# A state-space scan divided between TensorE and VectorE, fed from arrays stored in its row order

## The edit

In `scan_inputs_phase`, ScalarE now makes the fp32r high part of `xn`, GpSimd subtracts it for the low part, and GpSimd does the same for `bd`. The two stores per buffer become eight, so that the arrays `xn_d` and `bd_d` lie in memory as 128 rows, which are the contraction rows of the scan: 32 rows for each group of 8 batches, 4 parts each. In `scan_phase`, a half chunk of x is one load that TensorE reads as it lies, `bd` is loaded whole, and nothing is split any more. The products for u contract over 64 rows, with the groups of the upper and the lower 64 rows in turn, and add into the same banks as before. Groups 0 and 1 are decayed by TensorE: ScalarE writes the decay on a diagonal (`diag`, 8 steps ahead), and two float32 matmuls add decay times state on top of u; VectorE clips them straight from the bank. Groups 2 and 3 stay with VectorE as before, with their own clip. The outputs of the four groups go to four strips of 32 rows, and they are issued one step late, behind the next step's `grow`; every 4 steps y is copied, turned by two transposes and added. The first and the last chunk stand outside the loops.

In the cut diff below, most of the scan's removed lines and unchanged block headers are left out; the removed ones are in the listing above.

```diff
+        xn_high, xn_low = ([sb(f"{n}{s}", [S, EB, DI], f32r) for s in range(NS)] for n in ("xn_high", "xn_low"))
+        bd_high, bd_low = ([sb(f"{n}{s}", [S, EB, N_STATE], dt) for s in range(NS)] for n, dt in (("bd_high", f32r), ("bd_low", f32)))
...
+                def scan_rows(rows_d, i, s, part):
+
+                    return rows_d[bass.ds(i * 32 + (part * 8 + s * EB), EB), :, :].rearrange("b t c -> t b c")
+
...
+                        sp.wait_ge(xn_high_ok[s], n)
+                        for part in (0, 1):
+                            sp.dma_start(scan_rows(K["xn_d"], i, s, part), xn_high[s][:, :, :].bitcast(f32)).then_inc(xn_sent[s], 16)
+                        sp.wait_ge(xn_low_ok[s], n)
+                        for part in (2, 3):
+                            sp.dma_start(scan_rows(K["xn_d"], i, s, part), xn_low[s][:, :, :].bitcast(f32)).then_inc(xn_sent[s], 16)
...
-                        sp.wait_ge(bd_ok[s], n)
-                        sp.dma_start(K["bd_d"][bass.ds(first, EB), :, :].rearrange("b t s -> t b s"), bd[s][:, :, :]).then_inc(bd_sent[s], 16)
...
+                def send_bd(i, pair):
+                    for s in pair:
+                        sp.wait_ge(bd_low_ok[s], i + 1)
+                        for part in range(4):
+                            half = bd_low[s][:, :, :] if part % 2 else bd_high[s][:, :, :].bitcast(f32)
+                            sp.dma_start(scan_rows(K["bd_d"], i, s, part), half).then_inc(bd_sent[s], 16)
...
+                send(0, EARLY)
+                with sp.Fori(1, TURNS) as i:
+                    send_bd(i - 1, EARLY)
+                    send(i - 1, LATE)
+                    send_bd(i - 1, LATE)
                     send(i, EARLY)
-                    send(i, LATE)
+                send_bd(TURNS - 1, EARLY)
+                send(TURNS - 1, LATE)
+                send_bd(TURNS - 1, LATE)
...
+                        pool.wait_ge(xn_sent[s], 64 * n)
+                        pool.wait_ge(xn_high_ok[s], n)
+                        pool.tensor_tensor(xn_low[s][:, :, :], xn[s][:, :, :], xn_high[s][:, :, :].bitcast(f32), ALU.subtract).then_inc(xn_low_ok[s], 1)
...
+                def split_bd(n, pair):
+                    for s in pair:
+                        pool.wait_ge(bd_ok[s], n)
+                        pool.wait_ge(bd_sent[s], 64 * n)
+                        pool.sem_inc(bd_go[s], 1)
+                        pool.tensor_copy(bd_high[s][:, :, :], bd[s][:, :, :]).then_inc(bd_high_ok[s], 1)
+                    for s in pair:
+                        pool.wait_ge(bd_high_ok[s], n)
+                        pool.tensor_tensor(bd_low[s][:, :, :], bd[s][:, :, :], bd_high[s][:, :, :].bitcast(f32), ALU.subtract).then_inc(bd_low_ok[s], 1)
...
+                second(1, EARLY)
+                power(1, EARLY)
+                with pool.Fori(1, TURNS) as i:
+                    second(i, LATE)
+                    split_bd(i, EARLY)
+                    power(i, LATE)
                     second(i + 1, EARLY)
-                    second(i + 1, LATE)
+                    split_bd(i, LATE)
+                    power(i + 1, EARLY)
+                second(TURNS, LATE)
+                split_bd(TURNS, EARLY)
+                power(TURNS, LATE)
+                split_bd(TURNS, LATE)
...
+                        act.wait_ge(xn_sent[s], 64 * n)
+                        act.wait_ge(xn_ok[s], n)
+                        act.activation(xn_high[s][:, :, :], xn[s][:, :, :], ACT.Copy).then_inc(xn_high_ok[s], 1)
...
-                        dve.wait_ge(xn_sent[s], 16 * n)
+                        if needs_free(n):
+                            dve.wait_ge(xn_low_ok[s], n - 1)
...
+    QUART = 4
+    DIAGS = 8
+    ON_PE = 2
+    PARTS = 4
+    ROWS = PARTS * BG
+    WIDE = QUART * BG
...
-        PARTS = 4
...
-        x_in = [sb(f"x_in{k}", [PARTS * B, HALF, DI]) for k in range(2)]
...
-        bd_diag = [sb(f"bd_diag{k}", [PARTS * B, HALF, B, N_STATE], f32r) for k in range(2)]
...
+        x_part = [sb(f"x_part{k}", [128, HALF, DI]) for k in range(2)]
+        bd_all = sb("bd_all", [128, S, N_STATE])
+        bd_diag = [sb(f"bd_diag{k}", [128, HALF, 2 * BG, N_STATE], f32r) for k in range(2)]
+        c_diag = [sb(f"c_diag{k}", [128, QUART, G, HALF // QUART, WIDE]) for k in range(2)]
+        diag = sb("diag", [128, DIAGS, ON_PE, 128])
...
+        grown = sb("grown", [128, G - ON_PE, DI])
+        y_tok = sb("y_tok", [128, DI])
+        y_new = [sb(f"y_new{k}", [128, NH, 128]) for k in range(2)]
...
+        def bank(j, g):
+            return 2 * (j % 2) + g // 2
...
+        def load_x(sp, k, at):
+            sp.dma_start(x_part[k][:, :, :], K["xn_d"][:, bass.ds(at, HALF), :]).then_inc(x_loaded[k], 16)
...
+                sp.dma_start(bd_all[:, 0:STEPS, :], K["bd_d"][:, 0:STEPS, :]).then_inc(bd_loaded, 16)
+                load_x(sp, 0, 0)
                 sp.dma_start(decay[:, :, :], K["ad_d"].rearrange("(g b) s t -> (b s) g t", g=G)).then_inc(resident_in, 16)
                 sp.dma_start(c_all[:, :, :], K["c_d"].rearrange("(g b) s t -> (b s) g t", g=G)).then_inc(resident_in, 16)
+                load_x(sp, 1, HALF)
+                sp.dma_start(bd_all[:, STEPS:S, :], K["bd_d"][:, STEPS:S, :]).then_inc(bd_loaded, 16)
...
-                        sp.wait_ge(bd_low_ok[k], 2 * c)
-                        sp.wait_ge(x_parts[k], c)
-                        sp.sem_inc(load_go, 1)
-                        load(sp, k, c * STEPS + k * HALF)
+                        sp.wait_ge(u_done[k], c)
+                        load_x(sp, k, c * STEPS + k * HALF)
...
+                def spread_bd(c, k):
+                    for tt in range(HALF):
+                        pool.tensor_tensor(bd_diag[k][:, tt, :, :],
+                                           bd_all[:, bass.ds(c * STEPS + (k * HALF + tt), 1), :].to_broadcast([128, 2 * BG, N_STATE]),
+                                           same_batch[:, :, :].rearrange("p g b -> p (g b)").unsqueeze(2).to_broadcast([128, 2 * BG, N_STATE]),
+                                           ALU.mult).then_inc(bd_ok[k], 1)
+                def spread_c(c, k):
+                    now = c_all[:, :, bass.ds(c * STEPS + k * HALF, HALF)].rearrange("p g (q t) -> p g q t", t=QUART)
+                    for t in range(QUART):
+                        ins = pool.tensor_tensor(c_diag[k][:, t, :, :, t * BG:(t + 1) * BG],
+                                                 now[:, :, :, t].unsqueeze(3).to_broadcast([128, G, HALF // QUART, BG]),
+                                                 own[:, :].unsqueeze(1).unsqueeze(1).to_broadcast([128, G, HALF // QUART, BG]), ALU.mult)
+                    ins.then_inc(c_ok[k], 1)
+                    pool.tensor_copy(decay_now[k][:, :, :], decay[:, :, bass.ds(c * STEPS + k * HALF, HALF)]).then_inc(decay_ok[k], 1)
+                def add(c, i):
+                    pool.wait_ge(y_stored, c * (STEPS // QUART) + (i + 1))
                     for h in range(NH):
+                        into = xnT[:, h, :].rearrange("p (g b t) -> p g b t", g=G, b=BG)[:, :, :, bass.ds(c * STEPS + i * QUART, QUART)]
+                        ins = pool.tensor_tensor(into, into, y_new[i % 2][:, h, :].rearrange("p (g t b) -> p g b t", g=G, t=QUART), ALU.add)
                     ins.then_inc(y_added, 1)
+                def half(c, k, first=False, last=False):
+                    if not (first and k == 0):
+                        add(c + (k - 1), (2 * k - 1) % 4)
+                    add(c, 2 * k)
+                    if not last:
+                        pool.wait_ge(u_done[k], c + 1)
+                        spread_bd(c + 1, k)
+                        pool.wait_ge(y_raw, c * STEPS + (RING + (k + 1) * HALF))
+                        spread_c(c + 1, k)
+                pool.wait_ge(bd_loaded, 16)
                 for k in range(2):
+                    spread_bd(0, k)
+                    spread_c(0, k)
+                pool.wait_ge(bd_loaded, 32)
+                for k in range(2):
+                    half(0, k, first=True)
+                with pool.Fori(1, CHUNKS - 1) as c:
                     for k in range(2):
+                        half(c, k)
                 for k in range(2):
+                    half(CHUNKS - 1, k, last=True)
+                add(CHUNKS - 1, 3)
+                pool.wait_ge(y_added, CHUNKS * (STEPS // QUART))
...
                 def inputs(c, j):
                     k, tt = j // HALF, j % HALF
                     if tt == 0:
+                        pe.wait_ge(x_loaded[k], LOADED * (c + 1))
+                    pe.wait_ge(bd_ok[k], c * HALF + (tt + 1))
+                    for g in (0, 2, 1, 3):
+                        rows, own_batches = slice(g // 2 * 2 * ROWS, (g // 2 + 1) * 2 * ROWS), slice(g % 2 * BG, (g % 2 + 1) * BG)
+                        mm = pe.matmul(PS[:, bank(j, g), (g % 2) * DI:(g % 2 + 1) * DI], bd_diag[k][rows, tt, own_batches, :].rearrange("p b s -> p (b s)"),
```

(191 more changed lines are left out.)

113 lines of the change are left out of this document (16 added, 97 removed).

## The program it belongs to

```
# per batch b, state s (16), channel i (256), for t = 0 .. 127:
u[b, s, i]     = bd[b, t, s] * xn[b, t, i]
state[b, s, i] = min(max(ad[b, s, t] * state[b, s, i] + u[b, s, i], -10), 10)
y[b, t, i]     = sum over s of c[b, s, t] * state[b, s, i]
out[b, t, i]   = y[b, t, i] + D[i] * xn[b, t, i]
```

## Baseline

| what | value |
|---|---|
| measured time, median | 1784.91 us |
| profiled execution, own time | 1784.11 us |
| its span in the trace | 1782.4 us |
| mean granted TensorE clock | 0.907 |
| TensorE matmul busy | 1403.7 us (79%) |
| VectorE busy | 1255.6 us (70%) |
| GpSimd busy | 802.4 us (45%) |
| ScalarE busy | 714.4 us (40%) |
| first and last start of the scan's multiply-add (L1856) | 1132.1 and 1483.0 us |
| inputs of the scan, roughly | 920 to 1110 us |

### Profiler output for the unedited kernel

How to read it: one execution, slowest core, us unless ns; L and a number is a source line. 1 busy time by engine, 2 the same in 40 slices (tenths; PEclk the granted TensorE clock), 3 DMA queues, 4 the chain that set the end, 5 groups by cost and what they waited for, 6 DMA issues and landing times. The chain is left out here.

```text
span 1782.4 us, 31470 instructions
## 1 busy us (share of the span) xinstructions
PE 1403.7 (79%) x9608; PEld 1020.0 (57%) x9608; DVE 1255.6 (70%) x3241; ACT 714.4 (40%) x2355; POOL 802.4 (45%) x937
## 2 busy tenths in 40 slices
PE   4786877868767899999966673599999997884995
PEld 3665666656535666666644442355555555663774
DVE  3877877878646688888836774688988984443554
ACT  1443434434346678777732332211111111432442
POOL 0442424423311122222113344799999971474663
PEclk9998999989979999999986766799999997897998
DMA  5000000000099960000001013222222203011334
GB/s 175 1 0 0 0 0 0 0 0 0 6 223 206 205 104 0 0 0 0 0 11 29 29 30 90 51 51 50 50 50 50 50 0 98 25 46 52 93 85 155
DMA packets 113858, 89.88 MB, mean 50 GB/s; under 512 B 15078, under 2 KB 105066, under 8 KB 111490
## 3 DMA queue, kind: packets, MB, share of 16 engines
q1 hardware_dynamic: 109250, 80.61, 20.6%
q0 software_dynamic: 4544, 8.47, 1.5%
HBM read 43.63 MB, written 46.33 MB: 50 GB/s over the span
## 5 line engine op out<-in xcount | busy, mean ns | idle before, releaser
L1775 PE MATMUL PS<-x3T,c_diag 128*64 128x256 f32 x1024 | 249.5, 387 | 0.0
L1856 DVE SCALAR_TENSOR_TENSOR grown<-x3T,decay_now,PS 128x256 f32<-128x256 f32 x512 | 211.9, 476 | 40.6 <-PE PS L1760 31.1
L428 POOL TENSOR_TENSOR scored<-lifted,is_type 128x512 f32<-128x512 f32 x64 | 81.5, 1273 | 300.5 <-ACT lifted L362 300.5
L1775 PEld LDWEIGHTS PS<-x3T,c_diag 128*64 128x64 f32 x1024 | 130.5, 137 | 78.3 <-issue 1.2
L1689 POOL TENSOR_TENSOR bd_diag<-bd_part,same_batch 128x512 fp32r<-128x512 f32 x128 | 157.0, 1261 | 1.3
L939 ACT ACTIVATE weight<-PS,head_nmax 128x128 f32<-128x128 f32 x512 | 145.2, 385 | 17.1 <-DVE head_nmax L1072 17.1
L1760 PE MATMUL PS<-x_part,bd_diag 128*128 128x256 f32 x512 | 95.2, 309 | 36.5 <-POOL bd_diag L1689 35.6
L369 ACT ACTIVATE prob<-logit,neg_max 128x128 f32<-128x128 f32 x128 | 50.0, 392 | 174.5 <-DVE neg_max L482 174.5
L303 PE MATMUL PS<-ident,ac 128*128 128x128 f32 x512 | 72.3, 292 | 58.3 <-ACT v_tok L354 58.3
L1807 ACT ACTIVATE x_part<-x_in 128x2048 fp32r<-128x2048 f32 x16 | 30.6, 1911 | 214.6 <-PE PS L1760 194.9
L1760 PEld LDWEIGHTS PS<-x_part,bd_diag 128*128 128x128 f32 x512 | 69.4, 191 | 80.3 <-issue 58.5
(11 more groups left out here) (340 smaller groups left out, 3627.8 us busy)
## 6 DMA issues: line engine op xcount, KB each, us to landing
rows_d<-no_row SPq DMA_DIRECT2D x7, 3640.0 KB, 43.0
x_in<-xn_d SPq DMA_DIRECT2D x64, 256.0 KB, 4.0
xnT<-rows_d SPq DMA_DIRECT2D x78, 65.0 KB, 1.9
xn_d<-xn SPq DMA_DIRECT2D x16, 256.0 KB, 2.2
gateT<-y_d SPq DMA_DIRECT2D x16, 256.0 KB, 5.1
rows_d<-no_row SPq DMA_DIRECT2D x1, 3705.0 KB, 43.2
xT<-in_xT SPq DMA_DIRECT2D x1, 2048.0 KB, 9.6
mask<-in_mask SPq DMA_DIRECT2D x1, 2048.0 KB, 18.2
```

The lines of the kernel that those rows point to most:

```text
L428: pool.tensor_tensor(scored[s][:, :, 0:2, :], lifted[s][:, :, :, :], is_type[s][:, :, 0:2, :], ALU.mult)\
L1775: mm = pe.matmul(PS[0:WIDE, 4 + 2 * k + g // 2, (g % 2) * DI:(g % 2 + 1) * DI], c_diag[k][:, at:at + WIDE], state[j % RING][:, g, :], star ...
L1856: ins = dve.scalar_tensor_tensor(out=grown[:, g, :], in0=state[(j - 1) % RING][:, g, :], scalar=decay_now[k][:, g, tt:tt + 1], in1=PS[:, 2 ...
```

## A guess before measuring

The prediction took TensorE, GpSimd and VectorE, nearly full at once, to bound the scan's step. From 1785 us it took 64 for the loop and 10 for its start, added 8 for the inputs phase: 1719 us, range 1678 to 1755 us.

## Timing with the edit

New time over old: 0.9645, so faster.

The changed kernel takes 1720.69 us (median of 4, 1718.29 to 1726.15) against 1785.13 us for the kernel before in the same series. The ratio is 0.9645, 95% interval [0.9628, 0.9662]: 3.5% faster. The prediction was 1719 us.

A forecast was written before the change was run, and what follows sets the result against it.

The forecast's parts named there:

- three engines were nearly full: In the scan, of 100 us TensorE is busy 94.0, GpSimd 95.3, VectorE 89.2; a gain needs all three lighter.
- the strips would overlap: In the scan, outputs in four strips of 32 columns run side by side: 0.49 us a step instead of 1.95 us.
- the slower outcome: Scan strips do not overlap, outputs stay at 1.95 us, TensorE's step is 3.4 us: about 1870 us; chance of slower 0.07.
- the step at 2.25 us: One step of the scan's loop falls from 2.75 to 2.25 us, saving 0.5 us x 128 = 64 us.
- the wait between decay and clip: Decay and clip wait for each other across the scan's step, estimated at 0.3 us a step.
- VectorE's own step: In the scan, two multiply-adds at 0.41 us plus clips, with a second clip and a PSUM source: 1.9 us.
- TensorE's three groups: In each scan step, decays 0.97 us, inputs 0.37 us, outputs 0.49 us; with 0.14 us for turning, 1.97 us.
- The two small terms: Outside the scan's steps: about 10 us saved at the loop's start, 8 us possibly lost in the inputs phase.
- The start of the loop: Ahead of the scan's loop, the first splits and most of the first spread go, saving about 10 us.
- The inputs phase: Added work on ScalarE, GpSimd and queues, not full there; four times the stores and in-order GpSimd may cost 8 us.

## Review

### Why the prediction was right

The main cause: the scan's step, 2.76 us in the kernel before, was held by VectorE and TensorE at once, and the change shortened both, to 2.21 us. VectorE lost half of its decay multiply-adds (212 us of busy time became 112 us) to TensorE; TensorE paid 143 us for them out of what it won on the outputs, whose four groups now run at once in strips of 32 rows (249.5 us busy became 82.7 us). The loop shrank by 69.8 us and the kernel by 64 us, to 0.9645 of the time before.

- The prediction said that three engines were nearly full, so all had to be relieved. The runs bear this out for two of them. The kernel before took 1789 us in the series of the experiments; with the decays given back to VectorE the changed kernel took 1776 us, with full-width outputs 1875 us, and with both undone, so that only the layout, the output order and the relief of GpSimd were left, 1787 us. GpSimd, the fullest of the three by busy time (95 us of 100), was not what held the step: at 43 us of 100, with the other two about as full as before, the loop was only 9.8 us shorter. It may have become the bound at the new step, since its old 21 us for eight steps (95% of 8 x 2.76 us) exceed eight steps of 2.21 us; no run tried that.
- It said that the strips would overlap, by an attention stage whose 32-column matmuls took 0.035 us of busy time a record. They do: the outputs of a step take 0.57 us from their start to the next group's, against 0.49 us forecast and 1.82 us at full width. The Trainium skill, "TensorEngine Tiling (Array Packing)", section Key Properties, says that different tiles can run in parallel, and that a change of the tiling mode drains the engine. The trace agrees with the first by these two times. For the second it shows a price at most: the decays take 1.06 us where the strips follow and 0.97 us, as forecast, where full-width outputs follow, and the three groups of a step sum to 2.06 us, where 1.83 us was forecast from the busy time of a record.
- It put the slower outcome at about 1870 us, if the strips failed to overlap, from a step 0.65 us longer (83 us in the loop). With full-width outputs in place of the strips the kernel measured 1875 us, but by another sum: its loop lost 73.5 us, and 15 us were lost ahead of the loop. That the totals agree so well is luck.
- It put the step at 2.25 us: TensorE 1.97 us with 0.3 us for the wait between decay and clip (together 2.27 us), VectorE 1.9 us. The mean is 2.21 us, but it is made up otherwise. VectorE's own step was nearly right: 1.97 us from clip to clip where it does not wait for TensorE. The wait of 0.3 us did not come, since the clip of 0.69 us runs beside 1.00 us of outputs and inputs. TensorE's three groups take 2.06 us instead of 1.83 us and hold a plain step; the rest is in the steps that turn the outputs, up to 2.67 us; in every eighth step TensorE also waits 0.44 us for its own input products. So the reserve of 0.3 us covered other costs than the one it was named for, by about the right amount, and that is luck too.
- The two small terms were mis-sized, in opposite directions. The start of the loop was to save 10 us and saved 17 us: from the start of the scan's phase to the first multiply-add it is 32.3 us before and 15.2 us after. The inputs phase was to lose 8 us and lost 22 us: 12 us from its first matmul to its last computing instruction, and 10 us more until the next phase could start, in which one in-order queue issued the last turn's 20 stores, 0.4 to 0.75 us apiece, while nothing computed. The prediction counted the added stores as shared load on engines and queues that had room, and overlooked that what is left in an in-order queue at the end of a phase counts in full. This is read from the traces (the three kernels of the experiments, which share this phase, have the same 14.2 us of idle time); no run took the stores away, and what made the other 12 us stays open. Against the forecast the start saved 7 us more, the inputs phase lost 14 us more and the loop saved 6 us more; these errors nearly cancel, so the total, 1719 us forecast and 1720.69 us measured, was closer than its parts by luck.

### What to carry to other kernels

When two engines share a serial step about equally, cost them both after the change: moving work from one to the other is a loss by itself (here 83 us with full-width outputs) until the receiver has been freed, and freeing the receiver alone is nearly worth nothing (4 us). A third engine at 95% is not the bound by that number; see who waits for it. And when stores are multiplied, count those still queued when the phase's last result is ready, times the queue's issue time (here 20 stores in 11.5 us).

### What the runs showed of the hardware

The clip from PSUM takes as long as one of twice the size from SBUF: 0.69 us (median) for 512 float32 columns from PSUM, 0.42 us for 512 from SBUF, 0.695 us for 1024 from SBUF. The Trainium skill, "VectorE: DVE Perf Modes", section Why PSUM operands drop a tier, says that a PSUM operand holds a float32 operation at the single rate; these three times agree.

VectorE's work on SBUF can stand still while GpSimd writes there. Ahead of the loop VectorE multiplies `xnT` in two equal instructions, and GpSimd's clear of the wide weights runs beside the first. Before the change the clear took 3.66 us, after it 1.84 us, and 7.81 us in the changed kernel with all decays back on VectorE and full-width outputs. The two multiplies in these three runs, in this order (shortest, median and longest in ns):

```profile
L1667 DVE TENSOR_SCALAR xnT<-xnT,skip x2: 2334/3490/4645, 1101.8 to 1106.4; 128x4096 f32<-128x4096 f32 x2
```

```profile
L1726 DVE TENSOR_SCALAR xnT<-xnT,skip x2: 2334/2775/3216, 1125.5 to 1128.6; 128x4096 f32<-128x4096 f32 x2
```

```profile
L1724 DVE TENSOR_SCALAR xnT<-xnT,skip x2: 2334/5779/9224, 1130.6 to 1139.7; 128x4096 f32<-128x4096 f32 x2
```

The second multiply takes 2.33 us each time. The first takes 4.65, 3.22 and 9.22 us, and ends 2.15 us after the end of the clear in all three: it did next to nothing as long as GpSimd cleared.

The clips from SBUF show something of the same kind: in the changed kernel their mean is 502 ns at a median of 418 ns, and the first one took 4.35 us, while GpSimd went through its spreads without a pause:

```profile
1138.30 4.66 POOL L1745 TENSOR_TENSOR bd_diag<-bd_all,same_batch 128x256 fp32r<-128x256 f32 x8
...
1139.95 4.35 DVE L1935 TENSOR_SCALAR x3T<-grown 128x512 f32<-128x512 f32 x1
```

The clip from PSUM never left 680 to 693 ns. That GpSimd's work is the cause for the clips is read from the overlap alone; no run took it away.

With the decays on VectorE and the outputs in strips, TensorE waited for the state in each step, and its granted clock stood at 0.50 through the loop, the 1.2 GHz level, with its inputs and outputs visibly longer (0.79 and 1.08 us against 0.50 and 0.64 us). In the changed kernel, where it works without such waits, it was 1.00, the 2.4 GHz level. The slow level cost that run little, since VectorE held the step: with full-width outputs and the same work on VectorE the granted clock was 1.00, and the loop took 341.1 us against 337.4 us.
